# Expert blocks with the weights stationary, gate and up as two products, biases as columns

**Profiler page.** How to read it: one execution, slowest core, us unless ns; L and a number is a source line. 1 busy time by engine, 2 the same in 40 slices (tenths; PEclk the granted TensorE clock), 3 DMA queues, 4 the chain that set the end, 5 groups by cost and what they waited for, 6 DMA issues and landing times.

```text
span 672.6 us, 11100 instructions
## 1 busy us (share of the span) xinstructions
PE 552.5 (82%) x3678; PEld 368.9 (55%) x3716; DVE 487.7 (73%) x1009; ACT 230.5 (34%) x457; POOL 329.7 (49%) x296
## 2 busy tenths in 40 slices
PE   1485877849999999809879999989959999999970
PEld 1243333428777777504648566544347777777520
DVE  3888799976777777659887663749847777777588
ACT  1335765243333333103515343453323333333130
POOL 0363354765777776403140303054667677775360
PEclk9988998969999999957999999999979999999985
DMA  8875700044444521083200100110026454520099
GB/s 324 314 290 186 296 1 1 0 156 132 163 157 147 188 95 33 2 308 98 95 32 32 50 14 17 63 48 1 0 68 199 139 165 158 168 96 17 10 382 357
DMA packets 35554, 84.15 MB, mean 125 GB/s; under 512 B 8618, under 2 KB 8746, under 8 KB 34352
## 3 DMA queue, kind: packets, MB, share of 16 engines
q0 software_dynamic: 15040, 33.60, 15.3%
q1 hardware_dynamic: 13408, 37.13, 15.0%
q10 hardware_dynamic: 7056, 12.74, 5.0%
HBM read 61.92 MB, written 37.22 MB: 147 GB/s over the span
## 4 chain that ended last, share of the span: by engine, by line
PE 56%; DVE 27%; issue 6%; ACT 4%; DMA 3%; POOL 3%; ACTq 0%; another core or an unknown queue 0%; DVEq 0%; SPq 0%; POOLq 0%
PE bank L641 13%; PE bank L871 6%; PE bank L872 6%; PE bank L875 6%; PE bank L852 6%; DVE x L963 4%; DVE x L961 4%; DVE w L980 3%; DVE st L989 3%; PE bank L771 2%; PE bank L813 2%; PE bank L890 2%; PE bank L805 2%; PE bank L650 2%; PE bank L868 2%
## 5 line engine op out<-in xcount | busy, mean ns | idle before, releaser
L382 POOL DMA_INDIRECT y_d<-xT,sidx x94 | 95.3, 1014 | 58.5 <-DVE xT L1232 52.9
L376 POOL DMA_INDIRECT work<-xn_d,gidx x94 | 99.4, 1058 | 39.0 <-issue 25.7
L871 PE MATMUL bank<-w,xT 128*128 x376 | 89.1, 277 | 0.0
L872 PE MATMUL bank<-w,xT 128*128 x376 | 89.0, 276 | 0.0
L351 POOL TENSOR_TENSOR rstd<-veps,mhalf 128x4 f32<-128x4 f32 x12 | 13.5, 1121 | 144.8 <-DVE veps L998 144.8
L569 ACT ACTIVATE xT<-bank 128x128 f32<-128x128 f32 x94 | 26.1, 278 | 169.9 <-PE bank L875 169.9
L1211 DVE TENSOR_TENSOR xT<-xT,bank 128x128 f32<-128x128 f32 x94 | 27.0, 287 | 76.5 <-ACT xT L569 76.5
L641 PE MATMUL bank<-xT,sw 128*128 128x512 f16 x336 | 78.7, 393 | 4.4 <-ACT shared L494 2.2
L641 PE MATMUL bank<-w,work 128*128 x282 | 76.2, 379 | 1.6
L1223 DVE TENSOR_TENSOR xT<-bank,xT 128x512 f16<-128x512 f32 x94 | 63.8, 679 | 5.5 <-ACT xT L575 5.5
L852 PE MATMUL bank<-keep,work 128*128 128x128 f32 x376 | 58.5, 279 | 10.7 <-DMA work<-xn_d,gidx 10.7
(11 more groups left out here) (181 smaller groups left out, 1102.8 us busy)
## 6 DMA issues: line engine op xcount, KB each, us to landing
xT<-y_d SPq DMA_DIRECT2D x16, 512.0 KB, 7.4
w<-w_in SPq DMA_DIRECT2D x7, 1024.0 KB, 6.4
xn_d<-xn ACTq DMA_DIRECT2D x20, 256.0 KB, 2.0
work<-y_d SPq DMA_DIRECT2D x10, 512.0 KB, 7.5
x<-x_in SPq DMA_DIRECT2D x4, 1024.0 KB, 12.9
out<-x ACTq DMA_DIRECT2D x16, 256.0 KB, 5.6
w<-w_in SPq DMA_DIRECT2D x1, 3584.0 KB, 11.6
xn_d<-work ACTq DMA_DIRECT2D x12, 256.0 KB, 2.2
```

What stands on the lines that cost most here:

```text
L376: pool.indirect_dma_start(xg[:, s, :], None, xn_d[l][:, :], bass.IndirectOffsetOnAxis(ap=gidx[:, b:b + 1], axis=0), bounds_check=last_toke ...
L382: pool.indirect_dma_start(y_d[l][:, :], bass.IndirectOffsetOnAxis(ap=sidx[:, b:b + 1], axis=0), yo[:, s, :], None, bounds_check=last_resul ...
L871: pe.matmul(o, xgT[:, r, c, 0, :], weights(c, 0), start=False, stop=False)
L872: pe.matmul(o, xgT[:, r, c, 0, :], weights(c, 1), start=False, stop=False)
```

**Old kernel.**

| what | before |
|---|---|
| median of 3 runs | 675.87 us (675.8 to 677.84) |
| the profiled execution's own time | 674.91 us |
| its span in the profile | 672.6 us |
| TensorE matmuls busy | 552.5 us (82%), 3678 instructions |
| TensorE weight loads busy | 368.9 us (55%), 3716 instructions |
| VectorE busy | 487.7 us (73%) |
| ScalarE busy | 230.5 us (34%) |
| GpSimd busy | 329.7 us (49%) |
| chain that ended last, by engine | TensorE 56%, VectorE 27%, issue 6%, ScalarE 4% |

**Computes.**

```python
# B, S = 4, 512 -> T = 2048 tokens, DIM = 512, E = 16, K = 2, INTER = 128
def _L0_ffn_ref(x, ...):
    logits = xt @ router_w + router_b
    scores = softmax(logits) + router_bias
    # the 2 best of 4 groups by their largest score, then the 2 best experts in them
    gate = zeros((T, E)).at[arange(T)[:, None], idx].add(vals)
    def step(y, p):
        w1, b1, w2, b2, w3, b3, ge = p
        h = silu(xt @ w1 + b1) * (xt @ w2 + b2)
        return (y + ge[:, None] * (h @ w3 + b3), None)
    y, _ = scan(step, zeros_like(xt), (ew1, eb1, ew2, eb2, ew3, eb3, gate.T))
    z = silu(xt @ sw1 + sb1) * (xt @ sw2 + sb2) @ sw3 + sb3
    return y + z

x = L0_attn_x
x = x + 0.5 * _L0_ffn_ref(_layernorm(x), ...)
x = x + _L0_attn_ref(_layernorm(x), ...)      # one head, d = 128, 4 sequences of 512
x = x + 0.5 * _L0_ffn_ref(_layernorm(x), ...)
```

**Change tried.** Gate and up become two products of 128 columns each, in two banks, with the weights stationary and the transposed tokens streaming, so that the hidden values come out transposed already. The one-hot bias product and the transpose of the hidden rows go. The biases of all 47 blocks are computed once per mixture as columns, one per block; SiLU takes the first as its bias, and VectorE adds the second in the instruction that multiplies gate and up. ScalarE makes the high part of the hidden values, VectorE the low part. TensorE's order becomes: gate of b, output product of b - 2, one expert number's load, up of b, transpose of b + 2. The bias of the values in attention is projected once and added to the output bias.

```diff
-        b12 = sb("b12", [P, 2 * FI], BF16)
+        eb12 = sb("eb12", [E, 2 * FI])
+        eohf = sb("eohf", [E, NBP])
...
+        hb = s16[:, :].rearrange("p (n b) -> p n b", n=2)
...
-        e_h = ex1[:, 1792:2048].rearrange("p (s n) -> p s n", s=2)
-        e_hT = work[:, 5632:5888].bitcast(F16).rearrange("p (s v n) -> p s v n", s=2, v=2)
+        gate_bank, up_bank = (lambda b: bank[3 - b % 2]), (lambda b: bank[4 + b % 2])
+        HSLOTS = 4
+        e_hT = [a.bitcast(F16)[:, n * 2 * P:(n + 1) * 2 * P].rearrange("p (v n) -> p v n", v=2)
+                for a in (work[:, 5632:5888], ex1[:, 1792:2048]) for n in range(2)]
...
+            sp.dma_start(eb12[:, :], once_in[0:E, S_B12:S_B12 + 2 * FI]).then_inc(eb_s, 16)
...
+            def block_biases(l):
+                act.wait_ge(hbp_s, l + 1)
+                for n, scale in ((0, 1.0), (1, WS)):
+                    nc.scalar.activation(hb[:, n, :], bank[2][:, n * NBP:(n + 1) * NBP], ACT.Copy, scale=scale).then_inc(hb_s, 1)
             def block_act(l, b):
                 s = b % 2
-                act.wait_ge(egu_s, l * NB + b + 1)
-                nc.scalar.activation(e_silu[:, s, :], bank[3 + s][:, 0:FI], ACT.Silu, scale=1.0 / WS).then_inc(esilu_s, 1)
+                act.wait_ge(eg_s, l * NB + b + 1)
+                if b >= 2:
+                    act.wait_ge(eh_s, l * NB + b - 1)
+                else:
+                    act.wait_ge(hb_s, 2 * (l + 1))
+                nc.scalar.activation(e_silu[:, s, :], gate_bank(b)[:, 0:P], ACT.Silu, bias=hb[:, 0, b:b + 1],
+                                     scale=1.0 / WS).then_inc(esilu_s, 1)
+            def block_h_high(l, b):
+                act.wait_ge(eh_s, l * NB + b + 1)
+                if b >= HSLOTS:
+                    act.wait_ge(ed_s, l * NB + b - HSLOTS + 1)
+                nc.scalar.activation(e_hT[b % HSLOTS][:, 0, :], up_bank(b)[:, P:2 * P], ACT.Copy).then_inc(ehhi_s, 1)
...
-                    ins = pe.matmul(bank[5][:, i * P:(i + 1) * P], sel_bv[:, :], b12[:, 0:HD], start=False, stop=True)
...
-            def block_gate_up(l, b, e):
-                s, r = b % 2, b % AHEAD
-                pe.wait_ge(gTc_s, l * NB + b + 1)
-                if b >= 2:
-                    pe.wait_ge(eh_s, l * NB + b - 1)
-                o = bank[3 + s][:, 0:2 * FI]
-                pe.matmul(o, eoh[:, b:b + 1].to_broadcast([P, P]), b12[:, :], start=True, stop=False)
-                weights = lambda c, v: w12p[:, c, bass.ds(e * (4 * FI) + v * 2 * FI, 2 * FI)]
+            def block_biases(l):
+                if l == 0:
+                    pe.wait_ge(eb_s, 16)
+                pe.wait_ge(eid_s, l + 1)
+                for n in range(2):
+                    ins = pe.matmul(bank[2][:, n * NBP:(n + 1) * NBP], eb12[:, n * FI:(n + 1) * FI], eohf[:, :], start=True, stop=True)
+                ins.then_inc(hbp_s, 1)
+            def block_in(l, b, e, n):
+                r = b % AHEAD
+                o = (gate_bank(b) if n == 0 else up_bank(b))[:, 0:P]
+                weights = lambda c, v: w12p[:, c, bass.ds(e * (4 * FI) + v * 2 * FI + n * FI, FI)]
+                if n == 0:
+                    pe.wait_ge(gTc_s, l * NB + b + 1)
+                    if b >= 2:
+                        pe.wait_ge(esilu_s, l * NB + b - 1)
+                    elif b == 1:
+                        pe.wait_ge(hb_s, 2 * (l + 1))
+                elif b >= 2:
+                    pe.wait_ge(ehlo_s, l * NB + b - 1)
+                elif b == 1:
+                    pe.wait_ge(zc_s, NT * l + GT * BEFORE[l])
                 for c in range(KC):
-                    pe.matmul(o, xgT[:, r, c, 0, :], weights(c, 0), start=False, stop=False)
-                    pe.matmul(o, xgT[:, r, c, 0, :], weights(c, 1), start=False, stop=False)
-                pe.wait_ge(glo_s, l * NB + b + 1)
+                    pe.matmul(o, weights(c, 0), xgT[:, r, c, 0, :], start=(c == 0), stop=False)
+                    pe.matmul(o, weights(c, 1), xgT[:, r, c, 0, :], start=False, stop=False)
+                if n == 0:
+                    pe.wait_ge(glo_s, l * NB + b + 1)
                 for c in range(KC):
-                    ins = pe.matmul(o, xgT[:, r, c, 1, :], weights(c, 0), start=False, stop=(c == KC - 1))
-                ins.then_inc(egu_s, 1)
-            def block_h_T(l, b):
-                pe.wait_ge(eh_s, l * NB + b + 1)
-                if b:
-                    pe.wait_ge(ehTc_s, l * NB + b)
-                pe.transpose(bank[5][:, 0:P], e_h[:, b % 2, :], ident).then_inc(ehT_s, 1)
+                    ins = pe.matmul(o, weights(c, 0), xgT[:, r, c, 1, :], start=False, stop=(c == KC - 1))
+                ins.then_inc([eg_s, eu_s][n], 1)
             def block_down(l, b, e):
                 s = b % 2
-                pe.wait_ge(ehTc_s, l * NB + b + 1)
+                pe.wait_ge(ehlo_s, l * NB + b + 1)
                 if b >= 2:
                     pe.wait_ge(yo_s, l * NB + b - 1)
                 o = bank[6 + s][:, :]
                 pe.matmul(o, eoh[:, b:b + 1].to_broadcast([P, P]), b3[:, :], start=True, stop=False)
-                product(o, lambda v: e_hT[:, s, v, :], lambda v: w3p[:, bass.ds(e * (2 * D) + v * D, D)], False, True).then_inc(ed_s, 1)
+                product(o, lambda v: e_hT[b % HSLOTS][:, v, :], lambda v: w3p[:, bass.ds(e * (2 * D) + v * D, D)], False, True).then_inc(ed_s, 1)
...
-                pe.wait_ge(eid_s, l + 1)
-                ids = experts_of(0, 4)
+                block_biases(l)
+                ids = experts_of(0, 2)
                 for b in range(NB + 2):
                     if b < NB:
-                        block_gate_up(l, b, ids[b])
-                    if b % 4 == 2 and b + 2 < NB:
-                        ids += experts_of(b + 2, min(4, NB - b - 2))
+                        block_in(l, b, ids[b], 0)
+                    if b >= 2:
+                        block_down(l, b - 2, ids[b - 2])
+                    if b + 2 < NB:
+                        ids += experts_of(b + 2, 1)
+                    if b < NB:
+                        block_in(l, b, ids[b], 1)
                     if b + AHEAD - 1 < NB:
                         block_T(l, b + AHEAD - 1)
-                    if b == 1:
-                        pe.wait_ge(zc_s, NT * l + GT * BEFORE[l])
-                    if 1 <= b <= NB:
-                        block_h_T(l, b - 1)
-                    if b >= 2:
-                        block_down(l, b - 2, ids[b - 2])
...
+            pe.wait_ge(attw_s, 32)
+            pe.matmul(bank[2][:, :], keep[:, C_BQKV + 2:C_BQKV + 3].to_broadcast([P, P]), wo, start=True, stop=True).then_inc(bv_s, 1)
...
+                ve.tensor_scalar(eohf[:, :], eb[0:E, :], keep[0:E, C_EMOD:C_EMOD + 1], None, ALU.is_equal)
...
             def block_h(l, b):
-                s = b % 2
                 ve.wait_ge(esilu_s, l * NB + b + 1)
-                ve.tensor_tensor(e_h[:, s, :], e_silu[:, s, :], bank[3 + s][:, FI:2 * FI], ALU.mult).then_inc(eh_s, 1)
-            def block_hT(l, b):
-                s = b % 2
-                ve.wait_ge(ehT_s, l * NB + b + 1)
-                ve.tensor_copy(e_hT[:, s, 0, :], bank[5][:, 0:P]).then_inc(ehhi_s, 1)
+                ve.wait_ge(eu_s, l * NB + b + 1)
+                o = up_bank(b)
+                ve.scalar_tensor_tensor(out=o[:, P:2 * P], in0=o[:, 0:P], scalar=hb[:, 1, b:b + 1], in1=e_silu[:, b % 2, :],
+                                        op0=ALU.add, op1=ALU.mult).then_inc(eh_s, 1)
+            def block_h_low(l, b):
                 ve.wait_ge(ehhi_s, l * NB + b + 1)
-                ve.tensor_tensor(e_hT[:, s, 1, :], bank[5][:, 0:P], e_hT[:, s, 0, :], ALU.subtract).then_inc(ehTc_s, 1)
+                ve.tensor_tensor(e_hT[b % HSLOTS][:, 1, :], up_bank(b)[:, P:2 * P], e_hT[b % HSLOTS][:, 0, :],
+                                 ALU.subtract).then_inc(ehlo_s, 1)
...
                 for b in range(NB + 2):
                     if b < NB:
                         block_h(l, b)
-                    if 1 <= b <= NB:
-                        block_hT(l, b - 1)
                     if b + AHEAD - 1 < NB:
                         block_low(l, b + AHEAD - 1)
+                    if b < NB:
+                        block_h_low(l, b)
                     if b >= 2:
                         block_out(l, b - 2)
...
-            settle(bias_parts(b12[:, :], S_B12, 2 * FI, C_MASK, (1792, 1920)))
...
+            ve.wait_ge(bo_in_s, 16)
+            ve.wait_ge(bv_s, 1)
+            ve.tensor_tensor(bo[:, :], bank[2][:, :], bo[:, :], ALU.add).then_inc(bva_s, 1)
```

More of the change, by code:

```diff
@@ L82, in macaron_kernel @@
         sel_sb3 = sb("sel_sb3", [P, P], BF16)
-        sel_bv = sb("sel_bv", [P, P], BF16)
         eoh = sb("eoh", [P, NBP], BF16)
@@ L198, in macaron_kernel @@
         gT_s, gTc_s = sem("block_transposed"), sem("block_transposed_copied")
-        egu_s, esilu_s, eh_s = sem("block_gate_up"), sem("block_silu"), sem("block_h")
```

(18 more changed lines are left out.)

**After the run.** Change in run time: +4.8%.

The changed kernel takes 709.0 us (median; 705.8 to 712.32) against 676.6 us of the kernel before on the same chip (675.8 to 677.84). The ratio is 1.048, 95% interval 1.0425 to 1.053: it is slower by about 32 us, where 19 us less were forecast. The spans of the two profiled executions differ by 34 us, 706.6 us against 672.6 us.

A forecast was written before the change was run, and what follows sets the result against it. TensorE was taken to bound both expert stages, GpSimd close behind. Blocks falling from 2.83 to 2.64 us save 18 us, tails and VectorE about 2, column biases cost about 1: 675.9 - 19 = 657 us, 8 in 10 between 650 and 668.

The forecast's parts named there:

- the pace of the products: Expert blocks on TensorE: 24 products of 128 columns cost the same as 12 of 256, about 0.055 us each, weight loads hidden.
- the routing table: Its products change their weights each time and take 0.037 us each, so the weight load should hide.
- the sum: Whole kernel: 18 us from the blocks, about 2 us from tails and VectorE, minus about 1 for column biases: 657 us.
- The second failed step: TensorE's order in a block: the expert number's load stands behind 0.87 us of queued output product, so TensorE should not wait.
- The rival: Expert blocks: 24 register-addressed weight loads lag, 0.073 us a pair, not 0.055; block grows 0.21 us, 696 us; slower has 0.09.
- GpSimd needs 2.65 us a block as forecast: Expert blocks: GpSimd's 1.03 + 1.02 us, with 0.30 of issue before gather and before scatter, needs 2.65 us.
- the forecast's 2.61 us: TensorE's time per expert block, from 2.83 us, without the one-hot bias product and hidden-row transpose, 0.11 us each.
- the forecast of 2.64 us a block: Expert block time taken, with TensorE at 2.61 us and GpSimd close behind at 2.65 us.
- 18 us were forecast: Blocks of both mixtures: 0.19 us saved in each of 94 blocks, 18 us.
- about 2 us were forecast for this and shorter tails: Outside the blocks: a shorter tail of each stage and less VectorE work ahead of the first give back about 2 us.

**Why the prediction was wrong, and where it was right.**

The main cause of the loss is TensorE's instruction stream. Splitting gate and up doubled the instructions that compute a weight address from the expert's number, from 8 to 16 in a block, and with a number's load in every block the stream came to need about 3.2 us for a block in which the array has 2.65 us of work. With 8 of the 16 addresses taken away and everything else kept, the changed kernel takes 657.7 us and not 709.0 us.

| kernel | new addresses | loads of numbers | us |
|---|---|---|---|
| before the change | 940 | 24 | 676.6 |
| before, gate and up at fixed addresses | 188 | 24 | 676.3 |
| after the change | 1692 | 92 | 709.0 |
| after, numbers loaded four at a time | 1692 | 24 | 692.6 |
| after, no load in the blocks | 1692 | 2 | 664.0 |
| after, half the addresses of gate and up | 940 | 92 | 657.7 |
| after, gate and up at fixed addresses | 188 | 92 | 656.7 |

The run without loads was taken on another chip, where the kernel before took 674.3 us; beside the other four altered kernels it took 675.8 us.

- **The step that failed: the pace of the products.** The prediction let 24 products of 128 columns cost the same as 12 of 256 if a weight load hides, and took from the routing table, whose products ran 0.037 us apart, that it does. The weight load does hide: products of 128 columns with a fresh load each ran 0.055 us apart wherever the address was already there. But the table's addresses are known when the kernel is built, and those of the expert blocks are not. A product that needs a new one started 0.125 us after the last. So the row was read for the wrong kind of instruction, and the sum had no term for the instruction stream. The 752 addresses that one experiment took away were worth 709.0 - 657.7 = 51.3 us, 0.068 us each, near 0.125 - 0.055; since the loads of numbers have a part in it, this is a share of the loss and not the price of one instruction.
- **Why it had not shown before.** A product of 256 columns fills the array for 0.109 us, so most of an address hides behind it, and the rest behind the transposes and the output product, which need few instructions for their time. With the addresses of the old kernel fixed it took 676.3 us, no less than with them. Halving the columns of each product took the cover away in the same step that doubled the addresses.
- **The second failed step: "the load of an expert number stands behind 0.87 us of queued output product".** That holds only while something is queued. With the stream itself late there was no lead, and each load cost time: 709.0 - 664.0 = 45 us for the 90 loads in the blocks, 0.50 us each (by the ratios to the kernel before on each chip, 42 us and 0.47 us). With half the addresses taken away, the same 92 loads cost nothing that can be seen: TensorE's products ran without a gap. Loading four numbers at a time costs about (692.6 - 664.0) / 22 = 1.3 us for each load, and 16 us less in all. The traces' records of the loads are of the same size: 0.47 us on average for one number in the changed kernel, 1.22 us for four. The Trainium skill, in "DMA: Bandwidth & Descriptors", section on latency and other measured facts, gives about 600 ns as the floor of such a load. The traces do not agree: with half the addresses 87 of the 92 loads of one number took 0.30 to 0.32 us.
- **Which of the two is the main one.** Neither alone loses time against the kernel before: all addresses without loads take 664.0 us, all loads with half the addresses 657.7 us. Putting back the old number of addresses regains all 51 us, putting back the old loads 16 of them, which leaves 692.6 us, still slower than before. So the doubled addresses are what made the change slower, and the loads cost time only on top of them.
- **The rival had the direction, but not the cause or the size.** It was that register-addressed weight loads do not keep pace, at 0.073 us a pair, a figure for which it named no row; a block would grow by 0.21 us and the kernel take 696 us. The blocks grew by 0.40 us. The pace did fall short, but not because of the register: with all 24 loads of a block addressed by one, and 8 addresses in place of 16, the pairs ran 0.055 us apart. The Trainium skill, in "TensorE: Matmul & The Clock Gate", section "Back-to-back issue gap", states about 81 ns for a pair of load and product of 128 columns; worked out from it, as an estimate, 24 pairs take 1.94 us and not 1.31 us. The trace does not agree: 0.055 us a pair where no new address is needed. The changed kernel's mean comes near that figure, (3.23 - 0.44 - 0.86) / 24 = 0.08 us with transposes and output products taken off, but by its addresses and loads of numbers.
- **What was right, and what was luck.** Without the bottleneck the sum holds: the two runs with 8 and with none of the 16 addresses took 657.7 and 656.7 us where 657 us were forecast. GpSimd needs 2.65 us a block as forecast, gather and scatter of 1.03 and 1.02 us with 0.30 us of issue before each. TensorE's own work came to 2.65 us and not the forecast's 2.61 us, so that it was no faster than GpSimd; that the forecast of 2.64 us a block held all the same is luck. So is the total: with half the addresses the blocks of both mixtures were 16 us shorter, where 18 us were forecast, and the first of them began 4 us earlier, where about 2 us were forecast for this and shorter tails. In the changed kernel it began 5.1 us earlier (1.4 to 4.5 us in its altered versions): VectorE's preparation of the bias rows had lasted from 56.5 to 61.7 us and was on the path.

**What to carry to other kernels.**

Count the instructions and not only the columns when products are made smaller: each address that depends on a register is an instruction more, and it must fit behind the columns of the product that uses it. A row that is to show a pace must have the same kind of address as the work that it stands for. An engine that prints as busy for 19.97 of 20 us can still be starved by its own instruction stream; a group of equal products with two spacings, here 0.055 and 0.125 us, gives it away.

**What the runs showed of the hardware.**

- Where TensorE had no lead, a pair of load and product with a new register address started 0.125 us after the one before, and one with a reused or a fixed address 0.055 us. Reading one expert number took 0.30 to 0.60 us of its instruction stream in the blocks, reading four at once 1.0 us on average before the change and 1.2 us after it.
- Products of 128 columns with a fresh weight load each, printed as 0.10 us, ran 0.056 us apart without a gap.
- TensorE's instruction stream works ahead of its array: it gained up to 2.1 us while the second mixture's first products ran at the lower clock, the next blocks took 2.65 us each, and the loss came only as the lead was used up, over some five blocks.
- GpSimd has 0.30 us of issue before every gather and scatter, also when nothing is waited for.
- One thing stays open. In the changed kernel the last eight or so blocks of each mixture, and some early in the second, took 3.0 to 3.15 us, most others 3.2 to 3.45 us. The trace puts the difference into the load of the number, about 0.30 us in the former and mostly 0.5 to 0.6 us in the latter; the address instructions keep their 0.125 us. A low rate of transfers is not what a short load needs: with half the addresses nearly all took 0.30 us beside 174 GB/s, against 120 GB/s in the changed kernel. What makes a load long was not tried.
